# A hybrid layer stack on one core: the lowest two levels of the mixer split by head pairs, and one down half moved to the end

**Profile.** How to read it: one execution, slowest core, us unless ns; L and a number is a source line. 1 busy time by engine, 2 the same in 40 slices (tenths; PEclk the granted TensorE clock), 3 DMA queues, 4 the chain that set the end, 5 groups by cost and what they waited for, 6 DMA issues and landing times.

```text
span 1769.7 us, 40449 instructions
## 1 busy us (share of the span) xinstructions
PE 1666.1 (94%) x17108; PEld 1199.6 (68%) x17108; DVE 942.9 (53%) x1980; ACT 722.3 (41%) x1510; POOL 671.4 (38%) x852
## 2 busy tenths in 40 slices
PE   6579999999999999999999999999999999999988
PEld 3367458874688557884588746885578845887467
DVE  4764656356563657446563565636565465634521
ACT  3623463334632454234623346324542346332331
POOL 5643335243442426333352434424263242523110
PEclk9779999999999999999999999999999999999889
DMA  5110000000000000000000000000000000000000
GB/s 181 50 49 13 1 13 3 1 25 13 3 2 2 23 13 3 1 24 1 14 3 1 25 13 2 3 0 25 13 3 1 24 1 1 3 1 13 1 1 12
DMA packets 20387, 25.77 MB, mean 15 GB/s; under 512 B 1488, under 2 KB 18800, under 8 KB 20208
## 3 DMA queue, kind: packets, MB, share of 16 engines
q1 hardware_dynamic: 19872, 22.13, 3.9%
q0 software_dynamic: 336, 1.05, 0.2%
HBM read 18.98 MB, written 4.19 MB: 13 GB/s over the span
## 4 chain that ended last, share of the span: by engine, by line
PE 80%; DVE 8%; issue 3%; ACT 3%; POOL 1%; DVEq 0%; POOLq 0%; ACTq 0%
PE ring L1533 19%; PE ring L1548 18%; PE ring L1519 6%; PE ring L1694 5%; PE ring L1479 5%; PE attn_out L1714 5%; PE ring L1652 3%; PE ring L1587 3%; PE ring L1674 3%; PE ring L1677 2%; PE ring L1471 2%; PE ring L1697 2%; DVE maxes L1284 1%; PE ring L1557 1%; DVE big L1217 1%
## 5 line engine op out<-in xcount | busy, mean ns | idle before, releaser
L1284 DVE TENSOR_REDUCE maxes<-ring 128x2 f32<-128x1024 f32 (+6 forms) x293 | 197.8, 732 | 90.9 <-PE ring L1677 90.0
L717 POOL TENSOR_TENSOR rstd<-mean_var,eps_and_power 128x2 f32<-128x2 f32 x96 | 19.4, 202 | 480.4 <-DVE mean_var L1126 480.4
L1548 PE MATMUL ring<-w_down,big 128*128 128x256 f32 x768 | 172.3, 379 | 0.0
L769 POOL TENSOR_TENSOR big<-big,decay_blocks 128x256 f32<-128x256 f32 x192 | 140.9, 763 | 52.5 <-issue 48.9
L1548 PEld LDWEIGHTS ring<-w_down,big 128*128 128x128 f32 x768 | 144.3, 190 | 18.8
L740 POOL TENSOR_TENSOR mix<-mix,z_t 128x512 f32<-128x512 f32 x80 | 85.3, 1096 | 117.6 <-DVE mix L1173 117.6
L1694 PE MATMUL ring<-big 32*128 32x512 f32 (+3 forms) x1024 | 127.0, 480 | 0.9 <-issue 0.8
L1533 PE MATMUL ring<-maxes,w_mlp 128*128 128x256 f32 x512 | 125.2, 401 | 2.6 <-ACT maxes L921 2.2
L1217 DVE TENSOR_TENSOR big<-big,decay_blocks 128x256 f32<-128x256 f32 x192 | 122.2, 662 | 1.0
L982 ACT ACTIVATE big<-ring,up_bias 128x256 f32<-128x256 f32 x192 | 80.6, 471 | 94.2 <-PE ring L1533 94.2
L1533 PE MATMUL ring<-maxes,w_up 128*128 128x256 f32 x512 | 116.3, 381 | 0.7 <-ACT maxes L917 0.7
(11 more groups left out here) (192 smaller groups left out, 3304.1 us busy)
## 6 DMA issues: line engine op xcount, KB each, us to landing
x_in<-in_x SPq DMA_DIRECT2D x8, 512.0 KB, 3.8
out<-x_z_xb SPq DMA_DIRECT2D x8, 512.0 KB, 2.9
delta<-in_x SPq DMA_DIRECT2D x7, 512.0 KB, 4.0
w_mlp<-in_wm SPq DMA_DIRECT2D x2, 1024.0 KB, 6.3
w_mlp<-in_w_exp_t SPq DMA_DIRECT2D x1, 1028.0 KB, 9.4
v_ones<-in_w_con SPq DMA_DIRECT2D x1, 1024.0 KB, 11.6
w_mlp<-in_low_up SPq DMA_DIRECT2D x1, 1016.0 KB, 6.3
w_attention<-in_low_down SPq DMA_DIRECT2D x1, 1016.0 KB, 8.6
```

The source lines that it names most:

```text
L769: nc.gpsimd.tensor_tensor(kv, kv, dv.unsqueeze(2).to_broadcast([P, T // (2 * s), s]), ALU.mult).then_inc(*one(kg_level))
L1284: nc.vector.tensor_reduce(maxes[:, t % 2, qt, 32 * gs[0] + row:32 * gs[-1] + row + 1:32], banks[:, first:last, lo:hi], AX_X, ALU.max).then ...
L1548: ins = mm(ps[:, a * D:(a + 1) * D], gelu(tag, m)[:, tok:tok + P], wd[:, m, :], start=(m == 0), stop=(m == NF - 1))
```

**Starting point.**

- median of 3 runs: 1766.43 us (1762.59 to 1770.13)
- profiled execution: 1771.52 us, span 1769.7 us, mean granted clock 0.968
- PE (TensorE matmul) busy: 1666.1 us, 94%
- DVE (VectorE) busy: 942.9 us, 53%
- ACT (ScalarE) busy: 722.3 us, 41%
- POOL (GpSimd) busy: 671.4 us, 38%
- start of one merged stage, 860 to 883 us: PE busy 20.27 us, granted clock 0.98
- last batch's attention, 1652 to 1692 us: PE busy 39.01 us, granted clock 0.83
- behind it, 1692 to 1706 us: PE busy 7.63 us, granted clock 0.72
- up to the last down half, 1736 to 1769 us: PE busy 28.57 us, granted clock 1.00
- between output projection and MLP turn, on the chain that ended last: 1702.22 to 1705.74 us, in DVE and POOL

**Computes.**

```python
x = x + _L0_attn_a_ref(_layernorm(x), ...)   # mixer
x = x + _L0_ffn_ref(_layernorm(x), ...)      # "F"
x = x + _L0_attn_b_ref(_layernorm(x), ...)   # attention and MLP "M"
x = x + _L0_ffn_ref(_layernorm(x), ...)      # "G", same weights as "F"

# mixer, per batch and head (H = 4, Dk = 128, Dv = 64)
def step(h, xs):
    qi, ki, vi, wi = xs                      # receptance r, key k, value v, decay w
    kv = ki[..., :, None] * vi[..., None, :]
    oi = jnp.einsum('bhk,bhkv->bhv', qi, h + u[None, :, :, None] * kv)
    h = h * jnp.exp(wi)[..., None] + kv
    return (h, oi)

# feed-forward: butterflies folded into two 256x1024 / 1024x256 matrices by the kernel
h = jax.nn.gelu(butterfly(x @ W_exp + b_exp, up_weights) + up_bias, approximate=False)
y = butterfly(h, down_weights) @ W_con + b_con + down_bias

# attention block: 16 heads of 16, rotary, causal, residual inside
x = x + softmax(q @ k.T / 4, causal) @ v @ Wo + bo
h = gelu(layer_norm(x) @ W1 + b1, approximate=False) @ W2 + b2
```

**Patch.** In every merged stage the receptance product of the last head, the level steps 0 and 1 of the head pairs and the two transpositions of the MLP's input are put in another order. In the stage of the last batch (number 7, counting from 0), the first down half of "G" of batch 6 takes the places of the second one, and the second one goes behind the last batch's attention: three of its four steps ahead of the output projection, one behind the second normalization. Batch 7's residual uses another buffer (the idle delta tile), and the second half of batch 6's gelu results go to another part of the big tile. The count of the copied level steps follows the new order.

```diff
@@ -78,8 +78,10 @@
         return [("A", lv, i) for i in range(PAIRS if lv < SMALL else H)]
 
     o = [("divide", 3)] + [("w", h) for h in range(H)] + [("g",), ("wo", 0), ("wo", 1), ("norm", "M", 0), ("r", 0),
-                                                         ("r", 1), ("norm", "M", 1), ("r", 2), ("r", 3), ("tree",)]
-    o += level(0) + level(1) + [("zt", "M", 0), ("zt", "M", 1)] + up("M", 0, 0, 1)
+                                                         ("r", 1), ("norm", "M", 1), ("r", 2), ("tree",), ("A", 0, 0),
+                                                         ("r", 3), ("A", 1, 0), ("zt", "M", 0), ("A", 0, 1),
+                                                         ("zt", "M", 1), ("A", 1, 1)]
+    o += up("M", 0, 0, 1)
     o += level(2) + up("M", 0, 2, 3) + level(3) + [("xbm", 0)] + up("M", 1, 0, 1) + level(4) + [("xbm", 1)]
     o += up("M", 1, 2, 3)
     o += level(5) + dn("M", 0, 0, 1) + [("place",)] + level(6) + dn("M", 0, 2, 3) + [("norm", "G", 0)]
@@ -237,16 +239,33 @@
     return behind(o, (0, "zt", "B", 1), early[2:])
 
 
+def last_mixer(main):
+
+    o = [s for s in main if s[0:3] != (B - 2, "dn", "G")]
+    first = dn("G", 0, 0, 1, 2, 3)
+    for at, new in ((("zt", "B", 0), first[0:1]), (("proj", 0, 1, 0), first[1:3]), (("zt", "B", 1), first[3:])):
+        o = behind(o, (B - 1, *at), [(B - 2, *step) for step in new])
+    return o
+
+
+def kept_back(end):
+
+    second = [(B - 2, *step) for step in dn("G", 1, 0, 1, 2, 3)]
+    return behind(behind(end, (B - 1, "divide", NG - 1), second[0:3]), (B - 1, "norm", "M", 1), second[3:])
+
+
 def whole_program():
 
     ahead = [step for step in merged_steps(None, None, 0) + attention_steps(-1, 0) if step[0] == 0]
     first = merged_steps(0, None, 1 if B > 1 else None)
     until = first.index((0, "zt", "F", 0))
     o = folded_into(ahead + first[0:until]) + first_half(first[until:], attention_steps(0, 1 if B > 1 else None))
-    for b in range(1, B):
-        new = b + 1 if b + 1 < B else None
-        o += merged_steps(b, b - 1, new) + attention_steps(b, new)
-    return o + merged_steps(None, B - 1, None)
+    for b in range(1, B - 1):
+        o += merged_steps(b, b - 1, b + 1) + attention_steps(b, b + 1)
+    end = merged_steps(None, B - 1, None)
+    if B == 1:
+        return o + end
+    return o + last_mixer(merged_steps(B - 1, B - 2, None)) + attention_steps(B - 1, None) + kept_back(end)
 
 
 ROUNDS = "abc"
@@ -393,11 +412,19 @@
         zty = maxes[:, :, :, :].rearrange("p a t k -> p a (t k)")
         values = vaug[:, 0:NT * NH * 24].rearrange("p (m s e) -> p m s e", s=3, e=HD)
 
-        def gelu(tag, m):
-
+        xb_last = delta[:, :, :].rearrange("p c t -> p (c t)").rearrange("p (t d) -> p t d", t=NT)
+
+        def xb(b):
+            return xb_last if 0 < b == B - 1 else xb_all
+
+        def gelu(b, tag, m, hf):
+
+            cs = slice(hf * HT, (hf + 1) * HT)
             if tag == "F":
-                return big[:, m, :]
-            return big[:, 12 + m, :] if m < 4 else vaug[:, (m - 4) * T:(m - 3) * T]
+                return big[:, m, cs]
+            if tag == "G" and hf == 1 and b == B - 2:
+                return big[:, 8 + m // 2, m % 2 * HT:(m % 2 + 1) * HT]
+            return big[:, 12 + m, cs] if m < 4 else vaug[:, (m - 4) * T + hf * HT:(m - 4) * T + (hf + 1) * HT]
 
@@ -425,6 +452,8 @@
 
 
         def copied_number(lv, i):
+            if lv < 2:
+                return 2 * i + lv + 1
             return PAIRS * lv + i + 1 if lv < SMALL else PAIRS * SMALL + (lv - SMALL) * H + i + 1
 
         A_TOTAL = copied_number(len(LEVELS) - 1, H - 1)
@@ -864,18 +893,18 @@
                     if b == 0:
                         pool.wait_ge(bias_o_ready.h, 1)
                     pool.wait_ge(*after(z_ready["B"], NT))
-                    if b >= 1:
+                    if 1 <= b < B - 1:
                         pool.wait_ge(*count(x_out, b - 1, 16))
-                    plus(xb[:, :, :], z[:, :, :], bias_o).then_inc(*one(xbo_ready))
+                    plus(xb(b)[:, :, :], z[:, :, :], bias_o).then_inc(*one(xbo_ready))
                     plus(x[:, :, :], x[:, :, :], bias_m).then_inc(*one(xs_step))
                 elif kind == "xbm":
                     pool.wait_ge(*after(z_ready["M"], NT))
                     pool.wait_ge(*after(xs_step, 1))
                     ts = slice(2 * at[0], 2 * at[0] + 2)
-                    nc.gpsimd.tensor_tensor(xb[:, ts, :], x[:, ts, :], xb[:, ts, :], ALU.add).then_inc(*one(xbm_ready))
+                    nc.gpsimd.tensor_tensor(xb(b)[:, ts, :], x[:, ts, :], xb(b)[:, ts, :], ALU.add).then_inc(*one(xbm_ready))
                 elif kind == "xbg":
                     pool.wait_ge(*after(m_ready, 2))
-                    plus(xb[:, :, :], x[:, :, :], bias_f).then_inc(*one(xbg_ready))
+                    plus(xb(b)[:, :, :], x[:, :, :], bias_f).then_inc(*one(xbg_ready))
                 elif kind == "clear_maxes":
                     if b >= 1:
                         pool.wait_ge(*filled_count((b - 1, "up", "G", 1, NF // 2 - 1)))
@@ -884,7 +913,7 @@
                     nc.gpsimd.memset(maxes[:, :, :, :], 0.0).then_inc(*one(clear_maxes))
                 elif kind == "clear_values":
                     if b >= 1:
-                        pool.wait_ge(*filled_count((b - 1, "dn", "G", 1)))
+                        pool.wait_ge(*filled_count((b - 1, "dn", "G", 1 if b < B - 1 else 0)))
                     nc.gpsimd.memset(values[:, :, 1, :], 1.0).then_inc(*one(clear_values))
 
 
...
@@ -1543,9 +1572,8 @@
                     take(key)
                 ps = bank(key)
                 a = q // 2
-                tok = (2 * t + a) * P
                 for m in range(q % 2 * (NF // 2), (q % 2 + 1) * (NF // 2)):
-                    ins = mm(ps[:, a * D:(a + 1) * D], gelu(tag, m)[:, tok:tok + P], wd[:, m, :], start=(m == 0),
+                    ins = mm(ps[:, a * D:(a + 1) * D], gelu(b, tag, m, t)[:, a * P:(a + 1) * P], wd[:, m, :], start=(m == 0),
                              stop=(m == NF - 1))
                 if q == 3:
                     ins.then_inc(*filled(key))
```

More of the change, by code:

```diff
@@ L362, in hybrid_kernel @@
         xzb = sb("x_z_xb", [P, 3, NT, D])
-        x, z, xb = xzb[:, 0], xzb[:, 1], xzb[:, 2]
+        x, z, xb_all = xzb[:, 0], xzb[:, 1], xzb[:, 2]
         down_b = sb("down_bias", [P, D])
@@ L693, in _ @@
                     sp.wait_ge(*count(g_ready, b - 1, 2))
-                    sp.dma_start(out_dram[b - 1], xb[:, :, :]).then_inc(x_out.h, 16)
+                    sp.dma_start(out_dram[b - 1], xb(b - 1)[:, :, :]).then_inc(x_out.h, 16)
             sp.wait_ge(*count(g_ready, B - 1, 2))
-            sp.dma_start(out_dram[B - 1], xb[:, :, :]).then_inc(x_out.h, 16)
+            sp.dma_start(out_dram[B - 1], xb(B - 1)[:, :, :]).then_inc(x_out.h, 16)
             sp.wait_ge(x_out.h, 16 * B)
@@ L981, in hidden @@
                     m = 2 * m2 + a
-                    ins = nc.scalar.activation(gelu(tag, m)[:, hf * HT:(hf + 1) * HT],
+                    ins = nc.scalar.activation(gelu(b, tag, m, hf),
                                                bank(key)[:, a * HT:(a + 1) * HT], ACT.Gelu,
@@ L1382, in _ @@
                         dve.wait_ge(*after(xbo_ready, 1))
-                    add_back(("wo", *at), at[0], xb, xb, y2_ready)
+                    add_back(("wo", *at), at[0], xb(b), xb(b), y2_ready)
                     dve.wait_ge(*after(y2_ready, at[0] + 1))
-                    stat("M", at[0], rows(xb))
+                    stat("M", at[0], rows(xb(b)))
                 elif kind == "dn" and at[2] == 3:
@@ L1397, in _ @@
                         dve.wait_ge(*after(xbm_ready, t + 1))
-                        add_back(("dn", tag, t), t, xb, x, m_ready)
+                        add_back(("dn", tag, t), t, xb(b), x, m_ready)
                         dve.wait_ge(*after(m_ready, t + 1))
@@ L1403, in _ @@
                             dve.wait_ge(*after(xbg_ready, 1))
-                        add_back(("dn", tag, t), t, xb, xb, g_ready)
+                        add_back(("dn", tag, t), t, xb(b), xb(b), g_ready)
                 elif kind == "norm":
@@ L1420, in _ @@
                     elif tag == "M":
-                        norm("M", hf, rows(xb), z)
+                        norm("M", hf, rows(xb(b)), z)
                     else:
```

**Predicted.** TensorE, 94% busy, was taken to bound the kernel, so its idle and lower-clock time counts. Levels -10 us and end -2.5 us: 1766.4 - 12.5 = 1754 us, 1743 to 1766 in 8 of 10 cases.

**Outcome.** Run time went down by 1.0%.

| | before | after |
|---|---|---|
| median of 4 runs each | 1768.28 us (1762.59 to 1774.53) | 1748.71 us (1747.54 to 1749.87) |
| ratio | | 0.9897 (95% interval 0.9870 to 0.9924) |
| span of the profiled execution | 1769.7 us | 1747.8 us |
| PE busy | 1666.1 us, 94% | 1661.2 us, 95% |

What follows compares the result with a forecast made beforehand.

Steps and rivals of the forecast that it cites:

- The levels: Two lowest levels in seven merged stages: reordering was to save 1.4 us a stage, perhaps 0.3 more from the clock; -10 us.
- the end's 2.5 us: Program end: moved down half hides 5.7 of 6.9 us in gaps, against a new 3.2 us gap; net -2.5 us.
- the unexplained wait of the small products: TensorE wait without releaser in the two lowest levels, 22.9 us in the program; expected to go in the new order.
- way to the other side: Wait is small-instruction supply and returns elsewhere, turns wait for VectorE: +1 us a stage, +2 us at the end, 1775 us.
- the second normalization: VectorE's 3.09 us step before half 1's turn: next limit; MLP starts near 882.1 instead of 883.5, 1.4 us a stage.
- the clock would give 0.3 us a stage: Merged stages, where the MLP's first products ran slowly: perhaps 0.3 us a stage more from the clock.
- VectorE and GpSimd might take gain back: In the next levels these engines may take some of the gain back; no separate size given.
- hole of about 3.2 us: Last batch's stage, between mixer output and MLP turn: gap opens without the first down half, estimated from a 3.5 us gap.

**Why the prediction was right.**

The kernel is 1.0% faster, 1748.7 us; 1754 us was forecast, in a range of 1743 to 1766. The forecast was 12.5 us less than before, the medians gave 19.6 less. The levels, forecast at 10 us less, gave 16.8 when changed alone. The mechanism of the levels was right, their size was too small, and the end's 2.5 us are not shown.

The main cause is that TensorE no longer runs dry of instructions. The 256 small products of the two lowest levels and their weight loads use up a 16 KB block of instructions in 1.3 us, while 3.3 to 3.8 us pass from one block border until the next block runs. In six of seven merged stages TensorE therefore stood still for 1.9 to 2.4 us, 12.9 us in all, and in five its clock then fell to 1.2 GHz around the MLP's first products. In the new order 0.3 us of these stops is left. With the new order of the levels alone the kernel took 0.9896 of the time, as much as with the whole change (0.9897). Two runs show the cause: with 40 extra transpositions in the first batch all stops moved to within one product of the places computed from borders every 128 pairs; and with 12 us of useless products put into the old order between the small products the kernel got faster, 0.9965.

Point by point:

- That the unexplained wait of the small products would go once larger products stand between them: right, 22.9 us fell to 8.0, and what is left is nearly all in the first batch. The sum did not say what the wait is; only the way to the other side did (below).
- That the second normalization would be the next limit and the MLP would start 1.4 us earlier a stage: right. Counted from the first product of the output projection, the MLP's start went from 17.0 to 15.6 us in the mean of the seven, and the one remaining gap, 0.61 us, is for that normalization. One stage had no stop before, and there the new order is 1.05 us slower, 16.05 against 15.00, which the prediction left out.
- That the clock would give 0.3 us a stage, 2 us in all: the term that was too small. With the levels' order alone the stretch from the MLP's first product to the next feed-forward's was 0.9 us a stage shorter, 6.2 us in all (502.2 against 508.4), and the granted clock at its start, 0.66 to 0.83 in five stages before, was 1.00.
- That VectorE and GpSimd might take gain back in later levels, for which about 2 us were taken off: not seen; that stretch got shorter.
- The end, 2.5 us less, as the moved products fill 5.7 us of gaps behind the last attention and open one of 3.2 us in the last batch's stage: neither shown nor refuted. With the moved down half alone the ratio was 0.9981 (0.9955 to 1.0008). Its parts are in the trace. The hole of about 3.2 us that was expected in the last batch's stage is there, 2.82 us in one wait of the turn. Timeline of PE of the kernel after, last batch's stage:

```profile
1558.29 0.67 PE L1500 MATMUL ring<-ident,gate 128*128 128x128 f32 x4 [2.82 <-DVE gate L1161]
1558.80 4.44 PE L1562 MATMUL ring<-v,w_up 128*128 128x256 f32 x12
```

  Behind it the clock fell, 12 products in 4.44 us where 64 had taken 13.8 before. At the end the gap ahead of the output projection is filled: the chain goes through the moved products without a wait, and the projection's last half then follows at 0.22 us a product, where its 16 products had taken 6.61 us. The chain that ended last, of the kernel after (start, length):

```profile
1671.13 1.45 PE attn_out L1742 x8
1672.57 5.38 PE ring L1576 x24
1677.95 1.74 PE ring L1548 x8
```

  From the end of the last attention product to the start of the last addition it took 71.1 us against 74.0. But of the six profiled executions with the old end (one for each kernel) only three took 74.0; the other three took 71.7. The slower three were granted the lower clock for 10.2 us around the output projection, the other three for 3.4 us; the two with the new end not at all. So the new end gains 2.9 us or 0.6 there, as the clock falls. The stretch ahead of it, from the last batch's first feed-forward product to its last attention product, took 106.1 to 113.8 us in the eight profiled executions, 111.6 before and 113.8 after. The end's contribution is smaller than that.
- The strongest way to the other side, that the wait is one for the supply of small instructions and returns elsewhere: the first half was right and is the cause; it did not return, because a receptance product, two turns and the normalization's wait now lie between the quarters. With only a turn of 0.66 us between the halves stops of 1.3 to 1.7 us did stay, and the kernel still took 0.9884, with the clock up behind all of them. That a shorter stop keeps the clock up is seen in that run's trace alone.

**What to carry to other kernels.**

Where TensorE stops inside a long run of tiny products and no engine releases it, count its instructions between stops: a period of the instruction packet's size says that supply is the limit, and larger products should be woven in between rather than ahead. A stop costs more than its length when the clock falls behind it, so put a term for the clock of the following stretch into the sum, and expect it to differ from one execution to the next. Before crediting a reordering to the overlap it seems to make, fill the old gap with useless work and see whether the time falls too.

**What the runs showed of the hardware.**

- TensorE's instructions came in packets of 16.4 KB, about 128 pairs of weight load and product. Pairs of 32-column products went at 10 ns each, 1.3 us for a packet, and 3.3 to 3.8 us lay between a border and the first product of the next block in the kernel before.
- Behind stops of 1.9 to 2.5 us the clock fell in 14 of 19 stages (5 of 6 in the kernel before, 3 of 6 with the moved half alone, 6 of 7 with the 40 added transpositions). Behind the stops of 1.3 to 1.7 us with a turn between the halves it fell in none of 6.
- Transpositions added at 116.7 us, in the first batch, moved stops up to 1400 us later in the program, product by product. In the kernel before the borders' places in each stage decided whether it stopped: 161, 148, none, 250, 237, 224, 212.
- 12 us more of TensorE work took 0.35% off the time.
- Ten executions of one kernel with the old order of the levels differed by up to 17 us; four of the whole change by 2.3 us, four with only the receptance product moved by 12.5 us.
